# Attention kernel on 8 cores: constants in one transfer, an fp32 first projection, and a reordered prologue

### What does this kernel compute?

```python
x_q = einsum('dc,bcn->bnd', wq, x)
x_k = einsum('dc,bcn->bdn', wq, x)
attn = softmax(einsum('bnd,bdm->bnm', x_q, x_k), axis=-1)
attn = attn / (1e-9 + attn.sum(axis=1, keepdims=True))
x_v = einsum('dc,bcn->bdn', adj, x) + bv[None, :, None]
x_r = einsum('bdn,bnm->bdm', x_v, attn)
t = einsum('dc,bcn->bdn', adj, x - x_r) + bt[None, :, None]
t = (t - bn_mean) * rsqrt(bn_var + 1e-5) * gamma + beta      # per channel
out = layernorm(x + (x + relu(t)), axis=-1)
```

### What does the change do?

The query weights, the six vectors and adj are put side by side by the host and come in one transfer, issued between the two halves of map 0; the transfers of maps 1 to 3 are issued once map 0 has landed. The first projection multiplies the fp32 weights with the fp32 map (two products instead of six), into `att_ps`; the adjacency products of the prologue go to `turn_ps` and are made before the first scores. ScalarE makes the negated transpose. Pool splits map 0, VectorE splits q in five pieces, adds the value bias of map 0 straight from PSUM, and ScalarE copies the adj term alone. The warm-up products have 64 columns instead of 128, 14, 2 and 3 of them instead of 7 and 6. Values, attend and projection steps move by a slot or so in the first 16.

```diff
@@ -43,9 +43,9 @@
-def attention_kernel(nc, x, adj, wq_rep, vectors, out):
+def attention_kernel(nc, x, constants, out):
     B, C, N = x.shape
-    REP = wq_rep.shape[1]
+    REP = constants.shape[1] - C - len(VECTORS)
     D = REP // 3
...
@@ -66,9 +66,10 @@
-        adj_sb = sb("adj_sb", [P, C])
-        wq_sb = sb("wq_sb", [P, REP])
-        vec = sb("vec", [P, 6])
+        const_sb = sb("const_sb", [P, REP + len(VECTORS) + C])
+        wq_sb = const_sb[:, 0:REP]
+        vec = const_sb[:, REP:REP + len(VECTORS)]
+        adj_sb = const_sb[:, REP + len(VECTORS):REP + len(VECTORS) + C]
         zeros = sb("zeros", [P, P])
...
@@ -115,9 +116,7 @@
-        wq_loaded = sem("wq_loaded")
-        vec_loaded = sem("vec_loaded")
-        adj_loaded = sem("adj_loaded")
+        const_loaded = sem("const_loaded")
         x_loaded = [sem(f"x_loaded{i}") for i in range(XSLOTS)]
...
@@ -189,18 +188,19 @@
         START_SLOTS = 2 * NB
-
-        WARM = (7, 6)
+        WARM_COLUMNS = 64
+        FIRST_SPLITS = 5
+
+        WARM = (14, 2, 3)
...
             sp.dma_start(x_sb[:, 0, HALVES[0]], x[0][:, HALVES[0]]).then_inc(first_half_loaded, 16)
-            sp.dma_start(wq_sb[:, :], wq_rep).then_inc(wq_loaded, 16)
+            sp.dma_start(const_sb[:, :], constants).then_inc(const_loaded, 16)
             sp.dma_start(x_sb[:, 0, HALVES[1]], x[0][:, HALVES[1]]).then_inc(x_loaded[0], 16)
-            sp.dma_start(vec[:, :], vectors).then_inc(vec_loaded, 16)
-            sp.dma_start(adj_sb[:, :], adj).then_inc(adj_loaded, 16)
+            sp.wait_ge(x_loaded[0], 16)
             for b in range(1, XSLOTS):
...
@@ -228,6 +228,13 @@
+            def split_first_x(half):
+
+                cols = HALVES[half]
+                pool.wait_ge(x_hi_done, half + 1)
+                pool.tensor_tensor(x_lo[:, 0, cols], x_sb[:, 0, cols], x_hi[:, 0, cols].bitcast(F32),
+                                   ALU.subtract).then_inc(first_x_lo_done, 1)
+
             def split_x(b):
...
@@ -277,12 +284,13 @@
+            pool.wait_ge(made_const, 4)
+            split_first_x(0)
+            split_first_x(1)
+            scale_first_values(0)
             split_x(1)
-            add_bias(0, 0)
-            for k in range(NB):
+            for k in range(1, NB):
                 scale_first_values(k)
-                if k == 1:
-                    add_bias(0, 1)
                 if k == 4:
...
@@ -321,13 +329,22 @@
+            def round_first_q(t, half):
+
+                act.wait_ge(q_done, half + 1)
+                act.copy(t[:, 0, HALVES[half]], att_ps[0:REP, half, :]).then_inc(q_rounded, 1)
+
             def round_q(b):
-                cuts, inc = parts_of(b)
-                for h, cols in enumerate(cuts):
-                    act.wait_ge(q_done, 2 * b + inc * (h + 1))
-                    act.copy(qa[:, b % 2, cols], turn_ps[0:REP, cols]).then_inc(q_rounded, inc)
-                    act.copy(qb[:, b % 2, cols], turn_ps[0:REP, cols]).then_inc(q_rounded, inc)
+                act.wait_ge(q_done, 2 * b + 2)
+                act.copy(qa[:, b % 2, :], turn_ps[0:REP, :]).then_inc(q_rounded, 2)
+                act.copy(qb[:, b % 2, :], turn_ps[0:REP, :]).then_inc(q_rounded, 2)
+
+            def copy_first_adj(half):
+
+                act.wait_ge(vt_biased, half + 1)
+                act.copy(vt[:, 0, half * 4:half * 4 + 4, C:2 * C],
+                         turn_ps[:, :].rearrange("p (n w) -> p n w", n=4)[:, :, C:2 * C]).then_inc(vt_copied, 1)
...
@@ -366,22 +383,26 @@
             round_x(0, 0)
-            act.wait_ge(wq_loaded, 16)
+            round_first_q(qa, 0)
+            round_first_q(qb, 0)
+            round_first_q(qb, 1)
+            act.wait_ge(const_mm, 1)
+            act.activation(adj_sT_neg[:, :], turn_ps[:, 0:C], ACT.Copy, scale=-1.0).then_inc(neg_copied, 1)
+            act.copy(w_hi[:, C:2 * C], turn_ps[:, 0:C]).then_inc(w_hi_done, 1)
+            act.wait_ge(const_mm, 3)
+            act.copy(w_hi[:, 0:C], turn_ps[:, BANK:BANK + C]).then_inc(w_hi_done, 1)
+            act.copy(value_bias[:, :], turn_ps[:, BANK + C:BANK + 2 * C]).then_inc(w_hi_done, 1)
+            act.wait_ge(q_split, 3)
+            round_first_q(qa, 1)
+            round_x(0, 1)
             act.copy(wq_hi[:, :], wq_sb[:, :]).then_inc(wq_hi_done, 1)
-            round_x(0, 1)
-            round_q(0)
-            act.wait_ge(const_mm, 1)
-            act.copy(w_hi[:, C:2 * C], att_ps[:, 0, 0:C]).then_inc(w_hi_done, 1)
-            round_x(1)
-            act.wait_ge(const_mm, 3)
-            act.copy(w_hi[:, 0:C], att_ps[:, 1, 0:C]).then_inc(w_hi_done, 1)
-            act.copy(value_bias[:, :], att_ps[:, 1, C:2 * C]).then_inc(w_hi_done, 1)
             for t in range(START_SLOTS):
                 exponent(t // NB, t % NB)
-                if t == 1:
-                    copy_vt(0, 0)
-                if t == 3:
-                    copy_vt(0, 1)
+                if t == 0:
+                    copy_first_adj(0)
+                    round_x(1)
+                if t == 2:
+                    copy_first_adj(1)
                 if t == 4:
...
@@ -414,40 +435,44 @@
         def _(dve):
-            def split_first_x(half):
-
-                cols = HALVES[half]
-                dve.wait_ge(x_hi_done, half + 1)
-                dve.tensor_tensor(x_lo[:, 0, cols], x_sb[:, 0, cols], x_hi[:, 0, cols].bitcast(F32),
-                                  ALU.subtract).then_inc(first_x_lo_done, 1)
-
-            def split_q(b, part, half=0):
+            def split_first_q(part, cols, rounded):
                 t, r = ((qa, 2 * D), (qb, D))[part]
-                cuts, inc = parts_of(b)
-                cols = cuts[half]
-
-                dve.wait_ge(q_rounded, 4 * b + 2 * inc * (half + 1))
-                dve.tensor_tensor(t[r:r + D, b % 2, cols], turn_ps[r:r + D, cols],
-                                  t[r:r + D, b % 2, cols].bitcast(F32), ALU.subtract).then_inc(q_split, inc)
+                half, inner = cols.start // BANK, slice(cols.start % BANK, (cols.stop - 1) % BANK + 1)
+                dve.wait_ge(q_rounded, rounded)
+                dve.tensor_tensor(t[r:r + D, 0, cols], att_ps[r:r + D, half, inner],
+                                  t[r:r + D, 0, cols].bitcast(F32), ALU.subtract).then_inc(q_split, 1)
+
+            def split_q(b, part):
+
+                t, r = ((qa, 2 * D), (qb, D))[part]
+                dve.wait_ge(q_rounded, 4 * b + 4)
+                dve.tensor_tensor(t[r:r + D, b % 2, :], turn_ps[r:r + D, :],
+                                  t[r:r + D, b % 2, :].bitcast(F32), ALU.subtract).then_inc(q_split, 2)
...
-            def adj_parts():
+            def adj_low_part():
                 dve.wait_ge(w_hi_done, 1)
-                dve.tensor_scalar(adj_sT_neg[:, :], att_ps[:, 0, 0:C], -1.0, None, ALU.mult).then_inc(neg_copied, 1)
-                dve.tensor_tensor(w_lo[:, C:2 * C], att_ps[:, 0, 0:C], w_hi[:, C:2 * C].bitcast(F32),
+                dve.tensor_tensor(w_lo[:, C:2 * C], turn_ps[:, 0:C], w_hi[:, C:2 * C].bitcast(F32),
                                   ALU.subtract).then_inc(w_lo_done, 1)
...
                 dve.wait_ge(w_hi_done, 3)
-                dve.tensor_tensor(w_lo[:, 0:C], att_ps[:, 1, 0:C], w_hi[:, 0:C].bitcast(F32),
+                dve.tensor_tensor(w_lo[:, 0:C], turn_ps[:, BANK:BANK + C], w_hi[:, 0:C].bitcast(F32),
                                   ALU.subtract).then_inc(w_lo_done, 1)
+
+            def bias_first_values(half):
+
+                dve.wait_ge(vt_done, half + 1)
+                dve.tensor_tensor(vt[:, 0, 4 * half:4 * half + 4, 0:C],
+                                  turn_ps[:, :].rearrange("p (n w) -> p n w", n=4)[:, :, 0:C],
+                                  value_bias[:, None, :].broadcast_to([P, 4, C]), ALU.add).then_inc(vt_biased, 1)
...
@@ -529,11 +554,7 @@
-            split_first_x(0)
-            dve.wait_ge(wq_hi_done, 1)
-            dve.tensor_tensor(wq_lo[:, :], wq_sb[:, :], wq_hi[:, :].bitcast(F32), ALU.subtract).then_inc(wq_lo_done, 1)
-            split_first_x(1)
-            dve.wait_ge(vec_loaded, 16)
+            dve.wait_ge(const_loaded, 16)
             dve.tensor_scalar(bn_veps[:, :], vec[:, VAR:VAR + 1], EPS_BN, None, ALU.add).then_inc(bn_chain, 1)
...
@@ -542,29 +563,36 @@
                                      ALU.mult, ALU.mult).then_inc(bn_chain, 1)
-            dve.wait_ge(adj_loaded, 16)
             dve.wait_ge(bn_chain, 5)
...
-            split_q(0, 0, 0)
-            split_q(0, 1, 0)
-            split_q(0, 1, 1)
-            adj_parts()
-            split_q(0, 0, 1)
+            split_first_q(0, slice(0, 2 * P), 2)
+            split_first_q(1, HALVES[0], 2)
+            split_first_q(1, HALVES[1], 3)
+            adj_low_part()
+            product_low_part()
             for t in range(START_SLOTS):
...
                 if t == 0:
-                    product_low_part()
+                    split_first_q(0, slice(2 * P, BANK), 2)
```

(109 more changed lines are left out.)

### Where does the old version spend its time?

One profiled execution on the slowest core, in us unless ns is written; L12 is line 12 of the kernel. 1 busy time (PEld: TensorE's weight loads), 2 busy tenths in 40 slices (PEclk: granted clock), 3 DMA queues, 4 the chain that ended last, 5 costly groups with the idle time before them and its releaser, 6 DMA issues.

```text
span 394.2 us, 8319 instructions; the slowest of 8 cores (391.2 to 394.2 us)
## 1 busy us (share of the span) xinstructions
PE 381.0 (97%) x2943; PEld 360.5 (91%) x2943; DVE 290.6 (74%) x554; ACT 247.1 (63%) x364; POOL 150.8 (38%) x126
## 2 busy tenths in 40 slices
PE   6899999999999999999999999999999999999992
PEld 5689899999999999999999999999999999999992
DVE  2676876859688695968869596886958688695845
ACT  4587776584858657484865748486575847656311
POOL 1244235170623517062361705336170532615141
PEclk9799999999999999999999999999999999999998
DMA  6100001002003030200303011030301103010112
GB/s 184 41 3 0 2 2 53 2 2 91 17 0 109 2 106 2 76 32 2 108 0 108 2 62 47 0 109 2 106 2 53 55 2 109 0 55 2 54 55 106
DMA packets 5367, 17.41 MB, mean 44 GB/s; under 512 B 848, under 2 KB 976, under 8 KB 5328
## 3 DMA queue, kind: packets, MB, share of 16 engines
q1 hardware_dynamic: 5184, 16.64, 12.2%
q10 hardware_dynamic: 144, 0.26, 0.2%
HBM read 8.51 MB, written 8.39 MB: 43 GB/s over the span
## 4 chain that ended last, share of the span: by engine, by line
PE 94%; DVE 2%; DMA 1%; issue 1%; ACT 1%; DVEq 0%; SPq 0%; POOLq 0%; ACTq 0%
PE att_ps L706 58%; PE score_ps L680 15%; PE turn_ps L695 4%; PE turn_ps L696 4%; PE turn_ps L697 4%; PE turn_ps L755 3%; PE turn_ps L649 2%; PE turn_ps L650 2%; PE turn_ps L648 2%; DMA x_sb<-x 1%; PE score_ps L669 1%; DVE neg_max L436 0%; DVE last_stats L529 0%; ACT probs L347 0%; DVE y_sb L514 0%
## 5 line engine op out<-in xcount | busy, mean ns | idle before, releaser
L706 PEld LDWEIGHTS att_ps<-values,probs 128*128 128x128 f32 x2048 | 245.5, 191 | 9.3
L706 PE MATMUL att_ps<-values,probs 128*128 128x129 f32 x2048 | 246.4, 275 | 0.0
L347 ACT ACTIVATE probs<-score_ps,neg_max 128x1024 f32<-128x1024 f32 x128 | 142.8, 1116 | 76.7 <-DVE neg_max L436 76.7
L436 DVE TENSOR_REDUCE neg_max<-score_ps 128x1 f32<-128x1024 f32 x128 | 154.9, 1220 | 23.6 <-PE score_ps L680 23.1
L680 PE MATMUL score_ps<-qb,qa 96*128 96x512 f32 x256 | 84.5, 420 | 0.9 <-ACT probs L347 0.4
L257 POOL TENSOR_TENSOR values<-vt,values 128x512 f32<-128x512 f32 (+1 forms) x30 | 25.0, 833 | 130.0 <-DVE values L465 130.0
L241 POOL TENSOR_TENSOR vt<-vt,value_bias 128x512 f32<-128x512 f32 x32 | 40.9, 1280 | 78.7 <-ACT vt L337 78.7
L680 PEld LDWEIGHTS score_ps<-qb,qa 96*128 96x128 f32 x256 | 40.4, 192 | 3.2 <-issue 1.6
L337 ACT COPY vt<-turn_ps 128x1024 f32<-128x1024 f32 x32 | 32.4, 1011 | 16.7 <-PE turn_ps L697 16.7
L490 DVE SCALAR_TENSOR_TENSOR pre<-att_ps,col_inv,vt 128x128 f32<-128x128 f32 x128 | 37.6, 346 | 6.3 <-DVE col_inv L484 2.8
L695 PE MATMUL turn_ps<-w_hi,x_hi 128*128 128x256 f32 x128 | 38.2, 298 | 1.7 <-DVE w_lo L449 1.5
(11 more groups left out here) (69 smaller groups left out, 258.1 us busy)
## 6 DMA issues: line engine op xcount, KB each, us to landing
x_sb<-x SPq DMA_DIRECT2D x15, 512.0 KB, 5.2
out<-y_sb SPq DMA_DIRECT2D x15, 512.0 KB, 2.9
x_sb<-x SPq DMA_DIRECT2D x2, 256.0 KB, 3.8
out<-y_sb SPq DMA_DIRECT2D x1, 256.0 KB, 2.1
out<-y_sb ACTq DMA_DIRECT2D x1, 256.0 KB, 2.3
adj_sb<-adj SPq DMA_DIRECT2D x1, 64.0 KB, 4.6
wq_sb<-wq_rep SPq DMA_DIRECT2D x1, 48.0 KB, 2.8
vec<-vectors SPq DMA_DIRECT2D x1, 3.0 KB, 4.7
```

Source lines behind the costliest of these rows:

```text
L347: act.activation(probs[:, p, k, :], score_ps[:, k % 2, :], ACT.Exp, bias=neg_max[:, p, k:k + 1], accum_out=row_sum[:, p, k:k + 1]).then_in ...
L436: dve.tensor_reduce(neg_max[:, b % 2, k:k + 1], score_ps[:, k % 2, :], AX.X, ALU.max, negate=True).then_inc(max_done, 1)
L706: done = pe.matmul(att_ps[:, (b * NO + g) % 2, at:at + VW], probs[:, b % 2, i, j * P:(j + 1) * P], values[:, b % 2, i, :], start=(i == 0 a ...
```

### What were the times without the change?

| what | us |
|---|---|
| median of 3 runs | 395.21 (395.09 to 395.43) |
| profiled execution, slowest core | 394.2 (cores 391.2 to 394.2) |
| TensorE (PE) busy | 381.0 (97%) |
| VectorE (DVE) busy | 290.6 (74%) |
| ScalarE (ACT) busy | 247.1 (63%) |
| GpSimd (POOL) busy | 150.8 (38%) |

### What was predicted before the run?

The prediction took TensorE to bound the kernel almost everywhere, so only time saved before it fills at about 22 us counts: 395.2 - 2.5 = 392.7 us, range 391.2 to 394.5.

### Faster or slower?

The edit cost 0.87% of the run time.

| | before | after |
|---|---|---|
| median, us | 395.15 (394.34 to 395.43, 4 runs) | 398.45 (398.01 to 398.73, 4 runs) |
| ratio to before, 95% interval | | 1.0087 [1.0072, 1.0103] |
| span of the profiled execution, slowest core | 394.2 | 396.7 (cores 394.2 to 396.7) |
| median span of the cores, die 0 / die 1 | 392.5 / 392.6 | 395.0 / 394.7 |
| TensorE busy | 381.0 | 384.2 |

The two medians alone divide to 1.0084. The lateness is on all cores, not on one alone: the median span went from 392.55 to 394.9 us, the shortest from 391.2 to 394.2.

What follows compares the result with a forecast made beforehand.

Steps and rivals of the forecast that it cites:

- the first projection would start at about 4.8 us: Prologue: the two fp32 projections need no rounding, start at about 4.8 us when the constants are in, and end near 8.2.
- the scores of slot 4 at 19.1: Following slots 0 to 4, these scores come at about 19.1 us instead of 21.62, 2.5 us earlier.
- the full TensorE keeps: From about 22 us TensorE is full and its later work unchanged, so the 2.5 us saved ahead stays saved.
- The forecast gain: Whole kernel: 2.5 us off 395.2, giving 392.7 us; chance of faster 0.83.
- the bias and the splits on VectorE: Slower case: added VectorE work on the row-max chain, with serial Pool and low clock, gives back over 3 us: 396.0; slower 0.07.
- The fp32 projection: Prologue: each of two projections, two passes of 512 columns, takes 1.7 us by the warm-up rows.
- The values product: First values product at 11 us, 4.4 us earlier than 15.37; not all counts, as row maxima and exponentials pace the start.
- The low granted clock: Part of the slower case (396.0 us, slower 0.07): TensorE's granted clock at 0.50 for both values halves.

### Why was the prediction wrong?

The forecast was 392.7 us, 2.5 us faster; the kernel took 398.45 us, 0.87% slower than before.

**The main cause: the first warm-up, doubled in passes.** The prediction said that the first projection would start at about 4.8 us, when the constants are in, and gave the warm-up no term. The change has 14 warm-up products of 64 columns in place of 7 of 128, which takes no longer only if half the columns cost half the time. They did not: 28 passes took 6.21 us, 0.22 us each, where 14 passes of 128 columns had taken 3.32 us. The warm-up stood on TensorE until 7.4 us on all eight cores, while the constants were in at 4.6 to 6.3. With 7 of these products instead of 14 and nothing else altered, the kernel took 396.04 us, 1.0011 times the kernel before instead of 1.0087. VectorE's 17th row maximum, the first behind the 16 slots that the change reorders, came 2.23 us earlier on the median core. At equal number the two widths differ by 0.1 us: 14 passes of 64 columns took 3.22 us, 14 of 128 took 3.32. What the passes share is the weight load: each has one of 128 columns, and the 28 loads took 6.05 of the 6.21 us. That the load sets the pass is what the two shapes agree with; the width of the load was not varied. The Trainium skill says in "TensorE: Matmul & The Clock Gate", section "LDWEIGHTS (loading the stationary operand)", that a load's time goes with the columns of the stationary operand, as P / 1.2 ns; for 128 that is an estimate of 107 ns. The trace fits a pass that goes with the load and not with the moving columns, but it has 0.22 us a pass at this point of the run; the measurement decides.

**The second cause: the order of slots 3 to 7.** The prediction put the scores of slot 4 at 19.1 and said that "the full TensorE keeps" the lead from there. It did not follow the order behind slot 4. The change brings the projection of map 1 and one more attend (1.25 to 1.33 us each) ahead of the scores of slot 5, and by the scores of slot 6 it has run two attends more than the kernel before. That delays VectorE's row maxima, one for each slot: a lag of 1.49 us at the 5th, that of slot 4, is 2.87 at the 6th. With them it delays the split of q of map 1; and no attend is left to cover the wait for that split. TensorE was idle for 1.66 us between 29 and 32 us, where it had been busy throughout, and two cores then ran 32 to 36 us at a granted clock of 0.57 and were the slowest of the eight by 1.4 us. With only these five slots put back the kernel took 396.63 us (1.0020 times the kernel before), the idle stretch and the low clock were gone, and the median core was 0.77 us earlier. With both edits it took 395.50 us, 0.9997 [0.9987, 1.0007] times the kernel before.

**The balance on the median core of the profiled executions, at the 17th row maximum:** warm-up +2.23, slot order +0.77, all the rest of the change -0.70 us (the kernel with both edits stands there against the kernel before). The sum, +2.30, answers to the +2.37 us measured. The last term stands on one execution of each kernel. Over all executions on the experiments' chip, the median core of the kernel with both edits was not ahead (span 392.7 us against 392.35 before), and its slowest core was by 0.35 us (393.95 against 394.3).

**The forecast gain was too large even without the two.** Three terms were off.
- It took the slowest core before as the base and let it gain the whole 2.5 us. That core was late by its clock: its values product ran at a granted clock of 0.50, and its 5th row maximum was at 22.42, the median core's at 20.46. This was no single bad draw: in 24 of 25 executions of the kernel before on the experiments' chip the slowest core had a mean granted clock of 0.984 to 0.992 (in the profiled one, 0.987 and 0.991 on the two cores with a stretch at 0.50 in the prologue, 0.994 or more on the others), and the lowest of the 80 cores of the kernel with both edits was at 0.993. But there another lateness took its place. Scores of slot 4 at 19.1 mean a 5th row maximum near 19.9, as it stood 0.8 us behind them. With both edits six cores had it at 19.27 to 19.68, as forecast or earlier, and two at 21.09 and 21.74, and these were the two that got their constants late.
- It took the constants to be in at 4.8 on all cores. With 115 KB in one transfer they were in by 4.6 to 4.9 us on some cores and by 6.0 to 6.6 on others, and the slowest core counts. With the query weights sent ahead the projection started at 4.7 or earlier on seven cores and at 5.8 on one; the ratio was 0.9975 [0.9947, 1.0003].
- It named the bias and the splits on VectorE as the danger. From the 1st to the 2nd row maximum they cost about a microsecond (2.50 us between the two instead of 1.46 before). But the next scores did not wait for it in full: with both edits the median core's lead on the kernel before is 1.29 us at the 1st, 0.25 at the 2nd, and 0.94 again at the 5th. So this danger seems to have taken well under 1 us and not to have decided the outcome; no run took it away alone.

**What held.** Once TensorE is full again, a loss ahead of that point is time one for one: the lag at the 17th row maximum (2.37 us) is the lag of the median spans (394.9 against 392.55). The fp32 projection cost what was forecast: 3.4 us for both halves, 2.9 to 3.7 measured. The values product did come earlier than before, but by 0.4 us on the median core (14.07 instead of 14.48) and by 1.2 between the slowest ones (14.19 instead of 15.37), not by 4.4; that it would not count in full was forecast. The low granted clock was named as a danger, but at the wrong place: it came not on the values halves of map 0 but behind the idle stretch of 1.66 us.

### What carries over to other kernels?

A filler product ahead of real work is on the path the moment its data can arrive first: count its passes by the time of a pass in the trace, not by its columns, and let it end before the earliest core has its data. When work moves to an earlier slot, follow not only what it makes early but what it used to cover: look for the wait that it stood in front of. And forecast the median core and the slowest one apart: here the slowest was late by its granted clock before the change and by a late transfer after it, so the lead of the others did not become time.

### What did the runs show of the hardware?

- A product with 64 moving columns took as long as one with 128 while both had a weight load of 128 columns: 28 passes of 64 in 6.21 us and 14 in 3.22, 14 of 128 in 3.32 us. Later in the prologue both were shorter, and again alike: 6 passes of 64 in 0.78 us, 12 of 128 in 1.50 on the fastest cores.
- The granted clock read 1.00 from 0 to 7.4 us, yet those passes ran at 0.22 to 0.23 us, while the same product took about 0.14 later (4 passes in 0.56 us at 8.11 us on one core, the last one's drain included). At the start of the execution the granted clock did not show that the passes were slower.
- The same 115 KB transfer was in at two distinct times, 4.6 to 4.9 us and 6.0 to 6.6 us after the span's start, in every one of the four profiles with it, and not on the same set of cores each time. These are the starts of the VectorE instruction that waits for it.
- An idle stretch of 1.66 us was followed by a granted clock of 0.57 over the next 4 us on two cores of eight, and by 1.00 on the other six, which had been idle about as long; with the short warm-up all eight cores had the same idle stretch, 2.1 us earlier on the median core, and 1.00 behind it. At the low clock an attend of 12 passes took 2.47 us instead of 1.50.
